# Both halves of a head group's queries in one bank of weighted sums, and the fourth batch's projections moved ahead

### Which function is being tuned?

```python
xn = _layernorm(x)

# attention
v = _log_map(mu, xn)
q, k = proj_h(v @ Wq.T), proj_h(v @ Wk.T)      # clip to +-5, first number set to sqrt(1 + sum of squares)
vv = (v @ Wv.T) split into 16 heads of 8
sc = (-q0 * k0 + q[1:] . k[1:]) / dh ** 0.5
out = softmax(sc) @ vv                          # per head, then the heads side by side
attn = _project(_exp_map(mu, out @ Wo.T))       # norms, cosh and sinh, clip to +-8

# experts
probs = softmax(xn @ w_router.T); topw, topi = top_k(probs, 2); topw /= sum(topw)
ffn = sum over the two experts of topw * (silu(xn @ w_gate.T) * (xn @ w_up.T)) @ w_down.T

return x + attn + ffn
```

### What was edited?

The 16 steps of a group now add up in one bank: a stationary block has 18 columns instead of 9, for the first half of the queries the 9 of the values and 9 zeros behind them, for the second half 9 zeros and the 9 of the values, so the two halves land in neighbouring rows of each quarter. For that the tile of values has 9 columns of zeros between heads, set by GpSimd at the start. Only the last group keeps its halves apart. There are then 17 copies of the bank, 17 sets of transposes and 17 reads of them in the place of 32; a read of a whole group takes a wider reciprocal and two products. `attn` has one buffer in the place of two; the turnings and projections of a batch (but for the last) are set for steps 5 to 12 of the next one. The query, key and value projections of the fourth batch are set for steps 96 and 110 in the place of 156 and 170, and `exp_map` and its GpSimd parts for 4 steps later. VectorE's background work is put in order by `in_turn`, over all chains at once.

```diff
@@ -59,7 +59,7 @@
 GU_AT = {x + 2 + c: 3 * k + c for k, x in enumerate(X_AT) for c in range(3)}
 
 
-QKV_AT = {2: 28, 3: 36, 4: 44, 5: 51, 6: 2 * BSTEPS + 28, 7: 2 * BSTEPS + 42}
+QKV_AT = {2: 28, 3: 36, 4: 44, 5: 51, 6: 96, 7: 110}
 
 OWN = 5
 
@@ -72,6 +72,13 @@
 
 LOG_AT = 28
 
+
+
+SUMS = [(n, 2) for n in range(NG - 1)] + [(NG - 1, 0), (NG - 1, 1)]
+NSUM = len(SUMS)
+SUM_FIRST = [GSTEPS * n + (JT if qh == 1 else 0) for n, qh in SUMS]
+SUM_LAST = [GSTEPS * n + (JT if qh == 0 else GSTEPS) - 1 for n, qh in SUMS]
+
 MID, LATE = 0, 1
 
 
@@ -88,10 +95,10 @@
 
 
 
-    chains = [[(JT * c + (12 if FFN0 < JT * c + 12 < Y_AT[-1] else 10), "o", (c,)) for c in range(2 * NG - 1)
-               if c != LOG_AT // JT - 1]]
-
-    u += [(LOG_AT + 1, LATE, "o", (LOG_AT // JT - 1,))]
+
+    u += [(LOG_AT + 1, LATE, "o", (0,))]
+    chains = [[(last + (5 if FFN0 < last + 5 < Y_AT[-1] else 3), "o", (c,)) for c, last in enumerate(SUM_LAST[:-1])
+               if c]]
     chains += [[(5, "qkT", (1, 0)), (7, "st", (0, 0, 1))]]
     chains += [[(at, "xT", (b, 0)), (at + 1, "logits", (b, 0)), (at + 1, "xT", (b, 1)), (at + 2, "logits", (b, 1))]
                for b, at in ((1, 5), (2, 11), (3, 13))]
@@ -100,9 +107,11 @@
         chains += [[(at + 3, "vT", (hb,))] + [(at + 4 + j, "qkv", (hb, j)) for j in range(HJ)]
                    + [(at + (16, 20, 17)[(hb >= OWN) + (hb > OWN)], "qkT", (hb, 1)),
                       (at + (17, 22, 19)[(hb >= OWN) + (hb > OWN)], "qkT", (hb, 0))]]
-    for hb in range(NHB - 1):
-        at = BSTEPS * (hb // 2) + (61, 69)[hb % 2] if hb < NHB - 2 else 251
-        chains += [[(at, "aT", (hb,)), (at + 2 if hb < NHB - 2 else at + 1, "proj", (hb,))]]
+    for b in range(B - 1):
+        at = BSTEPS * (b + 1) + 5
+        chains += [[(at, "aT", (2 * b,)), (at + 2, "proj", (2 * b,)), (at + 4, "aT", (2 * b + 1,)),
+                    (at + 7, "proj", (2 * b + 1,))]]
+    chains += [[(251, "aT", (NHB - 2,)), (252, "proj", (NHB - 2,))]]
     taken = [v[:2] for v in u] + [(RANK_AT, MID)]
     full = lambda at, place: taken.count((at, place)) >= (2 if at < FFN0 - 4 else 1)
     for chain in chains:
...
@@ -158,7 +167,7 @@
         x_all = sb("x_all", [P, B, JT, D])
         xn_rows = sb("xn_rows", [P, NT, RW])
         v_all = sb("v_all", [P, B, JT, D])
-        attn = sb("attn", [P, 2, JT, D])
+        attn = sb("attn", [P, JT, D])
         wproj = sb("wproj", [P, 2, JT, D])
         osb = sb("osb", [P, QH])[:]
         th = sb("th", [P, 2, ST])[:]
@@ -189,11 +198,13 @@
         qss = [sb(f"qss{k}", [P, HJ * 2 * H]) for k in range(2)]
         rtmp = {n: sb("rtmp_" + n, [P, 3 * P])[:] for n in ("dve", "pool")}
         qkT = sb("qkT", [P, 2, 2, S], F32R)
-        vaug = sb("vaug", [P, 3, JT, H * VA])
+
+        vzero = sb("vaug", [P, 3, JT, (2 * H + 1) * VA])
+        vaug = vzero[:, :, :, VA:].rearrange("p a j (h u c) -> p a j h u c", h=H, u=2)[:, :, :, :, 0]
         qst = [sb(f"qst{k}", [P, S], F32R) for k in range(2)]
         kst = [sb(f"kst{k}", [P, S], F32R) for k in range(2)]
         ex = sb("ex", [P, 2, HG, QH])
-        orec = sb("orec", [P, HJ, HG])
+        orec = sb("orec", [P, HJ, HG, 2])
         w_ex = [sb(f"w_ex{k}", [P, WCOL]) for k in range(TB)]
         xs_s = [sb(f"xs_s{k}", [P, SJ, RW]) for k in range(TB)]
         y_at = [sb(f"y_at{k}", [P, SJ], U32) for k in range(TB)]
...
@@ -424,8 +435,10 @@
             g.iota(iota_t[:], [[1, FT]], base=0, channel_multiplier=0,
                    allow_small_or_imprecise_dtypes=True).then_inc(c, 1)
             g.memset(pick[:].bitcast(F32), 0.0).then_inc(c, 1)
-            one_cols = vaug[:].rearrange("p a j (h c) -> p (a j h) c", c=VA)[:, :, DH:VA]
-            g.memset(one_cols, 1.0).then_inc(s["vones"], 1)
+            for a in range(3):
+                g.memset(vzero[:, a], 0.0).then_inc(s["vones"], 1)
+                pool.wait_ge(s["vones"], 2 * a + 1)
+                g.memset(vaug[:, a, :, :, DH], 1.0).then_inc(s["vones"], 1)
             g.memset(zeros, 0.0).then_inc(s["zeros_set"], 1)
 
 
@@ -537,9 +550,9 @@
                     if at == 11:
                         times_root(hb)
                 for b in range(B - 1):
-                    if st == BSTEPS * (b + 1) + 16:
+                    if st == BSTEPS * (b + 1) + 20:
                         norms(b)
-                    if st == BSTEPS * (b + 1) + 34:
+                    if st == BSTEPS * (b + 1) + 38:
                         time_parts(b)
                 if st in Y_AT:
                     store(Y_AT.index(st))
...
@@ -796,16 +809,19 @@
                                   ).then_inc(s["lent_read"], 1)
                 elif kind == "o":
                     c = args[0]
-                    n, qh = c // 2, c % 2
+                    n, half = SUMS[c]
                     b, grp = n // GB, n % GB
-                    o = src.rearrange("p (t h r) -> p t h r", t=HJ, h=HG)
-                    V.reciprocal(orec[:], o[:, :, :, DH]).then_inc(s["o_rec"], 1)
+                    halves = (0, 1) if half == 2 else (half,)
+                    o = src.rearrange("p (t h r) -> p t h r", t=HJ, h=HG)[:, :, :, 0:len(halves) * VA].rearrange(
+                        "p t h (q c) -> p t h q c", c=VA)
+                    V.reciprocal(orec[:, :, :, 0:len(halves)], o[:, :, :, :, DH]).then_inc(s["o_rec"], 1)
                     dve.wait_ge(s["o_rec"], c + 1)
-                    V.tensor_tensor(
-                        attn[:, b % 2, qh * HJ:(qh + 1) * HJ, 32 * grp:32 * (grp + 1)].rearrange(
-                            "p t (h c) -> p t h c", h=HG),
-                        o[:, :, :, 0:DH], orec[:].unsqueeze(3).to_broadcast((P, HJ, HG, DH)), ALU.mult
-                    ).then_inc(s["lent_read"], 1)
+                    for i, qh in enumerate(halves):
+                        last = V.tensor_tensor(
+                            attn[:, qh * HJ:(qh + 1) * HJ, 32 * grp:32 * (grp + 1)].rearrange(
+                                "p t (h c) -> p t h c", h=HG),
+                            o[:, :, :, i, 0:DH], orec[:, :, :, i].unsqueeze(3).to_broadcast((P, HJ, HG, DH)), ALU.mult)
+                    last.then_inc(s["lent_read"], 1)
                 else:
                     hb = args[0]
                     V.tensor_copy(wproj[:, hb // 2 % 2, hb % 2 * HJ:(hb % 2 + 1) * HJ].rearrange("p j d -> p (j d)"),
@@ -1030,7 +1046,7 @@
 
                 t0, t1 = b * JT, (b + 1) * JT
                 halves = ((t0, t0 + HJ), (t0 + HJ, t1))
-                at = BSTEPS * (b + 1) + 10
+                at = BSTEPS * (b + 1) + 14
                 yield at
                 dve.wait_ge(s["lent_read"], PLACE["proj", (2 * b + 1,)] + 1)
                 for h in halves:
@@ -1177,45 +1193,36 @@
                 log_map_last(C)
                 yield 30, 0.8
                 expert_weights()
-
-                chains = [half_batch(hb) for hb in range(2, OWN + 1)]
+                yield from in_turn([half_batch(hb) for hb in range(2, OWN + 1)])
+
+            def half_batch(hb):
+                yield QKV_AT[hb] + 1, 0.9
+                scale_v(hb)
+                for at in projection(hb):
+                    yield at, 1.2
+
+            def in_turn(chains):
+
                 heads = [next(c) for c in chains]
                 while any(heads):
                     i = min((h, i) for i, h in enumerate(heads) if h)[1]
                     yield heads[i]
                     heads[i] = next(chains[i], None)
 
-            def half_batch(hb):
-                yield QKV_AT[hb] + 1, 0.9
-                scale_v(hb)
-                for at in projection(hb):
-                    yield at, 1.2
-
-            def background():
-
-
+            def own_times():
                 yield QKV_AT[OWN] + 18
                 times(OWN)
-                for b in range(B - 1):
-                    first, at = exp_map(b), BSTEPS * (b + 1)
-                    for slice_at in first:
-                        if slice_at > at + 28:
-                            break
-                        yield slice_at
-                    if b == 1:
-                        yield QKV_AT[6] + 1
-                        scale_v(6)
-                        parts = projection(6)
-                        yield next(parts)
-                        times_at = next(parts)
-                    yield slice_at
-                    yield from first
-                    if b == 1:
-                        yield times_at
-                        next(parts, None)
-                        yield QKV_AT[7] + 1
-                        scale_v(7)
-                        yield from projection(7)
+
+            def later_half_batch(hb):
+                yield QKV_AT[hb] + 1
+                scale_v(hb)
+                yield from projection(hb)
+
+            def background():
+
+
+                yield from in_turn([own_times()] + [exp_map(b) for b in range(B - 1)]
+                                   + [later_half_batch(hb) for hb in range(OWN + 1, NHB)])
```

(44 more changed lines are left out.)

### What did one profiled run look like?

How to read it: one execution, slowest core, us unless ns; L and a number is a source line. 1 busy time by engine, 2 the same in 40 slices (tenths; PEclk the granted TensorE clock), 3 DMA queues, 4 the chain that set the end, 5 groups by cost and what they waited for, 6 DMA issues and landing times.

```text
span 709.8 us, 13252 instructions
## 1 busy us (share of the span) xinstructions
PE 667.4 (94%) x4828; PEld 311.3 (44%) x4828; DVE 444.8 (63%) x1247; ACT 548.9 (77%) x677; POOL 266.0 (37%) x526
## 2 busy tenths in 40 slices
PE   4899999999899999999999999999999999999993
PEld 2434222333345555555555555454555555532231
DVE  7885624566377685655567668677666566823756
ACT  4677898887777887888787877776777788889982
POOL 2128777677502624222121452462531227240000
PEclk9999999999999999999999999999999999999997
DMA  3359013165834324132241432325245323116100
GB/s 134 120 167 339 24 40 110 61 188 166 260 130 140 117 91 146 54 123 93 77 152 52 142 93 71 126 68 190 77 152 195 92 58 136 42 60 267 60 1 30
DMA packets 34703, 82.48 MB, mean 116 GB/s; under 512 B 5932, under 2 KB 11187, under 8 KB 34640
## 3 DMA queue, kind: packets, MB, share of 16 engines
q1 hardware_dynamic: 29520, 72.67, 31.0%
q0 software_dynamic: 4544, 8.44, 3.5%
q10 hardware_dynamic: 576, 0.53, 0.2%
HBM read 49.16 MB, written 33.36 MB: 116 GB/s over the span
## 4 chain that ended last, share of the span: by engine, by line
PE 67%; POOL 12%; DVE 6%; ACT 5%; issue 4%; DMA 3%; SPq 2%; DVEq 0%; POOLq 0%
PE ps L1433 24%; PE ps L1451 14%; PE ps L1422 13%; POOL expert_in L486 9%; PE ps L1395 8%; PE ps L1331 4%; ACT ex L627 4%; PE ps L1370 1%; SPq L336 1%; PE ps L1457 1%; PE ps L1408 1%; POOL rtmp_pool L271 1%; DMA qst<-parts 1%; DMA xs_s<-expert_in 1%; DMA expert_in<-xn_rows,slot 1%
## 5 line engine op out<-in xcount | busy, mean ns | idle before, releaser
L627 ACT ACTIVATE ex<-ps 128x1024 f32<-128x1024 f32 x512 | 494.1, 1022 | 134.6 <-PE ps L1422 130.9
L1433 PE MATMUL ps<-ex,vaug 128*9 128x512 f32 x2048 | 269.1, 597 | 1.6 <-DVE osb L1084 0.8
L1422 PE MATMUL ps<-qst,kst 32*128 32x512 f32 x1024 | 165.8, 499 | 11.0 <-ACT ex L627 7.9
L1422 PEld LDWEIGHTS ps<-qst,kst 32*128 32x128 f32 x1024 | 67.6, 182 | 239.3 <-ACT ex L627 231.2
L506 POOL DMA_INDIRECT expert_out<-ys_s,y_at x78 | 80.2, 1028 | 182.8 <-DVE ys_s L795 152.5
L1451 PE MATMUL ps<-xs_hi,w_hi 128*128 128x256 f32 (+1 forms) x234 | 77.0, 329 | 0.8 <-DVE hT L1102 0.8
L486 POOL DMA_INDIRECT expert_in<-xn_rows,slot x64 | 63.6, 994 | 19.7 <-issue 19.5
L1451 PE MATMUL ps<-xs_hi,w_lo 128*128 128x256 f32 (+1 forms) x234 | 65.7, 281 | 0.0
L1451 PE MATMUL ps<-xs_lo,w_hi 128*128 128x256 f32 (+1 forms) x234 | 65.6, 280 | 0.0
L1099 DVE SCALAR_TENSOR_TENSOR ga<-th,ps 128x256 f32<-128x256 f32 (+1 forms) x117 | 48.5, 414 | 24.7 <-ACT th L637 24.4
L1395 PE MATMUL ps<-w_ex,hT 128*128 128x128 f32 (+1 forms) x468 | 62.6, 283 | 0.0
(11 more groups left out here) (230 smaller groups left out, 604.5 us busy)
## 6 DMA issues: line engine op xcount, KB each, us to landing
w_ex<-wpack SPq DMA_DIRECT2D x39, 544.0 KB, 3.7
parts<-qkT SPq DMA_DIRECT2D x64, 256.0 KB
kst<-parts SPq DMA_DIRECT2D x12, 512.0 KB, 4.7
qst<-parts SPq DMA_DIRECT2D x12, 512.0 KB, 6.3
xs_s<-expert_in SPq DMA_DIRECT2D x39, 129.0 KB, 3.8
expert_in<-w_ex SPq DMA_DIRECT2D x9, 512.0 KB, 9.2
xn_rows<-expert_out SPq DMA_DIRECT2D x4, 512.0 KB, 6.5
v_all<-expert_out SPq DMA_DIRECT2D x4, 512.0 KB, 7.7
```

The costliest lines, as they stand in the source:

```text
L627: A(ex[:, st % 2, 2 * hp:2 * hp + 2, :], ps[:, 2 * hp:2 * hp + 2, :], ACT.Exp, scale=DH ** -0.5, bias=SHIFT).then_inc(s["exp_done"], 1)
L1422: last = M(ps[:, h, :], kst[n % 2][rows, kb * P:(kb + 1) * P], qst[n % 2][rows, qh * QH:(qh + 1) * QH], start=True, stop=True)
L1433: last = M(bank(O_BANK)[32 * h:32 * h + VA, :], vaug[:, n // GB % 3, kb, at:at + VA], ex[:, st % 2, h, :], start=(kb == 0), stop=(kb == JT ...
```

### What were the times without the change?

| what | value |
|---|---|
| time, median of 3 runs | 713.3 us (710.41 to 713.9) |
| the profiled execution's own time | 711.57 us |
| its span in the trace | 709.8 us |
| TensorE matmuls, busy | 667.4 us (94%) |
| TensorE weight loads, busy | 311.3 us (44%) |
| ScalarE, busy | 548.9 us (77%) |
| VectorE, busy | 444.8 us (63%) |
| GpSimd, busy | 266.0 us (37%) |
| mean granted TensorE clock | 0.987 |

### Did it help?

The kernel needs nearly the same time, 0.43% less.

The changed kernel takes 709.65 us, the median of 12 executions; the kernel before, run beside it, 713.12 us, the median of 12. The ratio is 0.9957, with a 95% interval of 0.9937 to 0.9977: faster by 0.43%, or 3.1 us (the two medians lie 3.5 us apart), where 5.7 us were forecast. The profiled execution took 706.57 us (span 704.8) and is the fastest of the 12; the slowest took 714.91 us at a mean granted clock of 0.979, against 0.988 in the profiled one. So the two traces differ by 5.0 us, more than the medians do: part of what they show beyond the medians is chance.

What follows compares the result with a forecast made beforehand. TensorE was taken to bound the kernel through the expert stage; savings of 4.4 + 0.3 + 0.5 + 0.5 = 5.7 us gave 707.6 us, between 702 and 713.5 us, faster by over 0.5% at 0.62.

Steps and rivals of the forecast that it cites:

- The sets of transposes: Between steps 68 and 229 ten sets fall away, 10 x 0.44 = 4.4 us; one more near the end, about 0.3 us.
- GpSimd's zeroing "falls into idle time": At the start, before 33 us: GpSimd's longer zeroing falls into its idle time; no cost was counted.
- An earlier start of the scatters: Before step 66, GpSimd's scatters may start earlier once four sets of transposes go, saving 0.5 us.
- the way into step 68: Before step 66 the chain runs over GpSimd's scatters, then the stack's load of 5.85 us, on which the scores wait.
- The moves: Fourth batch's projections, moved to steps 96 to 130, may save up to 1 us of TensorE's waits; counted 0.5 us.
- The wider weights: Loads of 18 columns take 7 ns more; if all were exposed in some 160 steps, 9 us lost, about 717 us; doubted.
- the four sets that fall away before step 66: Before step 66, removing four sets of transposes should give almost nothing, as the chain there runs over scatters and a load.

### Why the forecast had the right direction and half of its size missing

The measured change is the sum of a gain and a loss. Merging the halves takes 11 sets of four transposes off TensorE in the stage from step 72 on, which TensorE bounds, and shortens it from 484.6 to 479.7 us. The zeroing that the merged layout needs holds VectorE up at the start, by 2.3 us to the first exponential, and by the medians costs 2 to 3 us at the end. Net, the ratio is 0.9957 (0.9937 to 0.9977), 3.1 us, where 5.7 us and 707.6 us were forecast. The measured 709.65 us lies in the range of 702 to 713.5 us, but the change is under the 0.5% by which the forecast called it more likely than not to be faster.

**The sets of transposes: right.** The forecast took 0.44 us for a set from the chain of waits, ten sets in the expert stage and a little for one at the end, 4.7 us in sum. With the halves kept apart again, all else as in the changed kernel, that stage took 485.41 us and not 479.72, and the whole 715.96 us. Eleven sets at 0.44 us are 4.8 us of these 5.7; the rest is about the spread of that stage among kernels with the halves alike (484.6 to 485.4 us apart, 479.7 to 480.3 together). With every set done twice the stage grew by 5.2 us for 12 sets, 0.44 us each. The price of a set was read from the chain and not from its four matmuls' 279 ns each, which overlap and would give 1.1 us.

**GpSimd's zeroing "falls into idle time": wrong, and this is the step that failed.** GpSimd was indeed idle until 33 us, but VectorE was not, and VectorE's work there leads to the first scores. Eight small casts that took 1.26 us took 3.76, and they and the four normalisations after them ended within 0.15 us behind the end of a memset of GpSimd. Without the memsets, with the halves apart, the casts took 1.29 us and the kernel 713.79 instead of 715.96 us; with the halves together and the zeroing kept out of VectorE's way the casts took 1.03 us, the first exponential came at 29.85 instead of 32.24 us, and the kernel took 706.86 instead of 709.65 us. So the loss is 2.2 and 2.8 us in the two comparisons of medians, about what the merging's gain lacks; resampling the listed executions gives an estimate of 1.1 to 3.5 us and 0.8 to 6.3 us for them. A smaller hold was there before the change: GpSimd's memset of the tile of zeros ended at 4.70 us and the casts at 5.10, while in the kernel whose zeros came by transfers, with no memset beside the casts after 4.01 us, all eight took 0.78 us. VectorE's slower instructions stand plainly in the profile's timeline, but no wait is shown for them: they are only longer.

The Trainium skill, "SBUF — State Buffer", section "SBUF: two separate sides", says that VectorE and GpSimd share a pair of memory ports as an exclusive lock, held for a whole instruction. The same page of the Trainium skill, section "Who interferes with whom", names casts and `tensor_scalar` among the VectorE operations that can take it. The traces agree: casts ended at 7.59 us behind a memset's 7.52, normalisations at 11.42 behind 11.27, while the aggregates, which ran inside the third memset, took 0.64 us with it and without it.

**An earlier start of the scatters, 0.5 us: wrong in sign, and the way into step 68 only half right.** The first scatter was issued at 93.67 us and not at 91.96, since the whole stretch began later. The forecast let the chain run over GpSimd's scatters and the load of stacked queries into step 68. In the trace of the kernel before it does, with 12% of the chain on GpSimd. In the changed kernel's trace GpSimd has 0% and TensorE 82%: the chain reaches that load over TensorE's and ScalarE's own steps. TensorE waited 1.0 us for the load, against 1.4 us before, so the two ways are nearly of one length. A lost start reached step 72 in both pairs of traces that differ in the zeroing. With the halves together, step 72 came at 206.22 us, and at 203.84 with the zeroing out of the way; the first scatter came at 93.67 and 91.38. With the halves apart, step 72 came at 210.42 us with the long memsets and at 208.18 without, but there the scatters began at 94.77 and 94.30 us and the last one ended at 178.21 and 180.36. So it isn't the scatters alone that carry the loss to the end.

**The moves, 0.5 us: nothing.** With the moved turnings and projections alone the ratio is 1.0006 (0.9983 to 1.0029). The two waits of TensorE that the forecast named, 1.3 us on scaled rows and 0.8 us on hidden rows, are gone from that trace, but the stage from step 72 took 485.09 us against 484.62: one turning and one projection of the first batch now lie inside it.

**The wider weights, the way in which it could have ended slower: right to doubt.** A load of 18 columns took 96 ns against 88, near the forecast's 7 ns, and a step's weighing added 0.98 us to the chain in both kernels.

**What stays open.** In the two profiled executions the loss at the start was made up before step 68: from the first exponential to step 72 the kernel before took 176.45 us and the changed one 173.98, and the scatters 85.4 and 83.1 us. In the traces this stretch took 174.0 to 175.2 us in three kernels with the halves together and each set done once, and 176.5 to 177.7 us in three with them apart. So the four sets that fall away before step 66, which the forecast put at almost nothing (1.8 us at 0.44 us each), may count there as well. That is not shown: the profiled executions of the changed kernel and of the one with the zeroing out of the way are the fastest of theirs, and no run took away these sets alone. Executions of the changed kernel range from 706.57 to 714.91 us, the slower ones with a lower mean clock (0.988 in the fastest, 0.977 to 0.979 in the two slowest), and where in those the clock fell no trace of them shows.

### What carries over to other kernels?

Price what leaves a pipelined engine by what it adds to the chain of waits, and count it only in the stage that this engine bounds: 11 sets at 0.44 us were 5 us of 713. An idle engine's work is not free if it shares something with the engine that leads: look at what the leader does at that time, and compare its instructions' durations and not only its waits. Here half of the zeroed columns, one wait and six transfers gave back 2.8 us.

### What did the runs show of the hardware?

Plain memsets on GpSimd (128 x 2376 in 2.07 to 2.14 us, 128 x 1024 in 1.02 us) made VectorE's casts and `tensor_scalar` wait for their end, and left the batch-norm aggregates (0.64 us for eight) at their pace. A memset of 0.95 us likewise left the batch-norm statistics at theirs, 1.65 us for eight against 1.63. Products with 18 stationary columns added 0.98 us a step to the chain, as those with 9 did. In one trace a late transfer went with more than the wait itself: where TensorE waited 3.7 us for a load, the granted clock was 0.57 in the 8 us from 195 to 203 us, and a step's weighing took 1.39 us in the chain in the place of 0.98. In the other six traces that wait was 1.6 us at most and the clock there 1.00; that the wait brought the clock down is not shown by a run of its own.
